# The routing stage of a two-layer attention and expert kernel in a new order

## The diff under test

Every normalised tile has its own place (`xng` with 16 tiles instead of 4), so nothing waits for a store or a transpose before a tile is normalised. Tiles 0 to 13 are normalised between the instructions of the last attention tiles. Transposes and gate products go by pairs of tiles, with 256 columns to a gate product; three transposes of pairs and two gate products stand inside the last two steps of the attention pipeline. The gate bias is added with the maximum on VectorE instead of in ScalarE's copy. The value blocks of the two batches have a buffer each (`VBD`), written with six wide copies instead of sixteen; output values use four PSUM banks instead of two. The order of keys, latent keys, rank, output values and routing products on TensorE is new. The routing products are in fp32r, with the weight split in two parts, made on GpSimd: 32 products of 120 columns (token, high part, low part; 40 columns each) instead of fp32 products of 78 columns.

```diff
-        xng = payload[:].rearrange("p t v c -> p (t v c)")[:, 0:RING * D].rearrange("p (r d) -> p r d", r=RING)
+        xng = over.enter_context(nc.sbuf_tensor("xng", [P, NT, D], F32))
+        payload = sb("payload", [P, TOP * NT, 3, NCW], F32R)
+        rowhot = sb("rowhot", [P, 2, 8, P], F32R)
+        VBD = (work0[:, 0:PADDED], vbd1[:])
+        WBANK = (2, 3, 0, 1)
...
# GpSimd
+                if 2 * i + u == NT - 1:
+                    pool.wait_ge(sA["s_ps"], NT)
+                    nc.gpsimd.memset(lg, 0.0).then_inc(sC["zero"], 1)
             pipeline(body)
             deviation_of(NT - 1)
-            nc.gpsimd.memset(lg, 0.0).then_inc(sC["zero"], 1)
-            nc.gpsimd.memset(work0[:], 0.0).then_inc(sC["zero"], 1)
+            pool.wait_ge(sB["xn_ready"], NT)
+            for b in range(B):
+                nc.gpsimd.memset(VBD[b], 0.0).then_inc(sC["zero"], 1)
...
+            pool.wait_ge(sB["weights"], 1)
+            for k in range(TOP):
+                for v in range(2):
+                    last = nc.gpsimd.tensor_tensor(payload[:, NT * k:NT * k + NT, 1 + v, :], chhot[:, NT * k:NT * k + NT],
+                                                   bcast(thl[:, v, k].bitcast(F32), 2, NCW), ALU.mult)
+                last.then_inc(sB["weights_in"], 1)
...
# VectorE
+            BEFORE = {NT - 1: (2, 6), NT: (10, 14)}
+            BEHIND = {NT - 2: (0, 2), NT - 1: (6, 10)}
...
+                if n in (NT - 1, NT):
+                    for m in range(*BEFORE[n]):
+                        normalise2(m)
...
+                if n in (NT - 2, NT - 1):
+                    for m in range(*BEHIND[n]):
+                        normalise2(m)
...
-            dve.wait_ge(sA["x1_kept"], NT)
-            dve.wait_ge(sC["zero"], 1)
-            for n in range(NT):
-                normalise2(n)
-                if n % 2 and n >= 5:
-                    tile_max((n - 5) // 2)
+            for b in range(B):
+                r = slice(GROW * b, GROW * b + E)
+                links[0] += 1
+                nc.vector.tensor_scalar(gmax[r], gmax[r], gb[r, 0:1], gb[r, 0:1], ALU.subtract, ALU.add).then_inc(sB["chain"], 1)
...
# TensorE
+            def gate(p):
+                pe.wait_ge(sB["xT_sb"], p + 1)
+                wait(pe, sB["lg_sb"], p - 1)
+                for k in range(DK):
+                    last = nc.tensor.matmul(ps[0:E, 2 + p % 2, 0:PAIR * P], gw[:, k, :], xnT2[:, p % 2, k, :], start=k == 0, stop=k == DK - 1)
+                last.then_inc(sB["lg_ps"], 1)
...
+                if n == NT - 1:
+                    pe.wait_ge(sA["sub_done"], 2 * NT)
+                    pe.wait_ge(w0_in, 144)
+                    transpose_pair(0)
+                if n == NT:
+                    transpose_pair(1)
+                    gate(0)
...
+                if n == NT:
+                    transpose_pair(2)
+                    gate(1)
...
+            for p in range(3, NPR):
+                transpose_pair(p)
+                gate(p - 1)
+            gate(NPR - 1)
...
-                    last = nc.tensor.matmul(ps[:, 6, 0:2 * NCH], rowhot[:, g % 2, q % 8], payload[:, q].rearrange("p v c -> p (v c)"),
+                    last = nc.tensor.matmul(ps[:, 6, 0:3 * NCW], rowhot[:, g % 2, q % 8], payload[:, q].rearrange("p v c -> p (v c)"),
...
-            for m in range(2):
+            for m in range(NJ):
                 output_values(0, m)
             route(0)
-            output_values(0, 2)
+            output_values(1, 0)
             route(1)
-            output_values(0, 3)
+            output_values(1, 1)
             route(2)
             route(3)
-            output_values(0, 4)
-            for m in range(NJ):
+            for m in range(2, NJ):
                 output_values(1, m)
```

More of the change, by code:

```diff
@@ L27 @@
 NCH = (TOP * B * S + E * (P - 1)) // P
+NCW = NCH + NCH % 2
 NSTR = 3
@@ L39 @@
 FMIN = float(np.finfo(np.float32).min)
-PAD = P + 2 * LK + P
+STRIDE = 2 * LK + P
+PADDED = P + NP2 * STRIDE + LK + 3
+PAIR = 2
+NPR = NT // PAIR
 VW1 = HD + 1
@@ L179, in build @@
         phase = ExitStack()
-        lg_all = sb("lg_all", [P, B, S])
-        lg = lg_all[0:GB, 0]
+        over = ExitStack()
+        xng = over.enter_context(nc.sbuf_tensor("xng", [P, NT, D], F32))
+        over.close()
+        over = ExitStack()
+        below = over.enter_context(nc.sbuf_tensor("below", [P, NT, LK], F32))
+        over.close()
+        payload = sb("payload", [P, TOP * NT, 3, NCW], F32R)
+        cmp8 = sb("cmp8", [P, NCH, E])
+        sb("to_kbd", [P, 4 * DK * D + DK * B * HC * LK + 2 * B * LK - DK * D - 3 * TOP * NT * NCW - NCH * E])
+        lg_all = sb("lg_all", [P, TOP * NT * NCW])
+        lg = lg_all[0:GB, 0:S]
+        chhot = lg_all[:].rearrange("p (t c) -> p t c", c=NCW)
         gpart = sb("gpart", [GB, TPB])
@@ L201, in build @@
         rc = sb("rc", [P, 2, TOP * NT])
-        rowhot = sb("rowhot", [P, 2, 8, P])
-        chhot = sb("chhot", [P, TOP * NT, NCH])
-        payload = sb("payload", [P, TOP * NT, 2, NCH])
-        xng = payload[:].rearrange("p t v c -> p (t v c)")[:, 0:RING * D].rearrange("p (r d) -> p r d", r=RING)
-        vsum = rowhot[:].rearrange("p g t q -> p (g t q)").rearrange("p (e d) -> p e d", e=E)
-        cmp8 = sb("cmp8", [P, NCH, E])
+        small = (TPB + GB + 2 * NT * E + TOP * NT + NT + TOP * NT * E + 2 + 2 * NT * E + 4 * E + E * E + 6 * TOP * NT)
+        sb("to_wq", [P, B * 2 * HC * LK - TOP * NT * NCW - small - 2 * E])
+        over = ExitStack()
+        xnT2 = over.enter_context(nc.sbuf_tensor("xnT2", [P, 2, DK, PAIR * P], F32))
+        over.close()
+        over = ExitStack()
+        vsum = over.enter_context(nc.sbuf_tensor("vsum", [P, E, D], F32))
+        over.close()
+        rowhot = sb("rowhot", [P, 2, 8, P], F32R)
+        thl = sb("thl", [P, 2, TOP, NT], F32R)
         ce = sb("ce", [P, NCH])
@@ L213, in build @@
         unit = sb("unit", [P, 2 * E])
+        over = ExitStack()
+        vbd1 = over.enter_context(nc.sbuf_tensor("vbd1", [P, PADDED], F32))
+        over.close()
         indT = sb("indT", [E, NT, P], F32R)
+        sb("rest_of_vbd1", [P, PADDED - NT * P])
         tri = sb("tri", [P, P])
@@ L388, in _, with store @@
                 sp.dma_start(wkr[:, 1, RD * a + half:RD * a + RD], io["L1_xattn_w_k_rope"][:, 0:half]).then_inc(c_w, 16)
+            def store(n):
+                b, j = tile_at(0, n)
+                sp.wait_ge(sB["xn_ready"], n + 1)
+                sp.dma_start(io["xn_dram"][P * (TPB * b + j):P * (TPB * b + j + 1), :], xng[:, n, :]).then_inc(stored[n % RING], 16)
+            for n in range(NT - 2):
+                store(n)
             sp.wait_ge(sA["x1_ready"], NT)
@@ L493, in _ @@
                     pool.wait_ge(sB["rowhot_used"], 4)
-                    nc.gpsimd.memset(vsum, 0.0).then_inc(sB["vsum_zero"], 1)
+                    nc.gpsimd.memset(vsum[:], 0.0).then_inc(sB["vsum_zero"], 1)
                 if it:
@@ L593, in _, with evac_xT2, evac_logits @@
             evac_q(0, 0)
+            def evac_xT2(p):
+                act.wait_ge(sB["xT_ps"], p + 1)
+                wait(act, sB["lg_ps"], p - 1)
+                nc.scalar.activation(xnT2[:, p % 2], ps[:, p % 2, :].rearrange("p (k q) -> p k q", k=DK), ACT.Copy).then_inc(sB["xT_sb"], 1)
+            def evac_logits(p):
+                act.wait_ge(sB["lg_ps"], p + 1)
+                if p == 0:
+                    act.wait_ge(sC["zero"], 1)
+                for b in range(B):
+                    last = nc.scalar.activation(lg[GROW * b:GROW * b + E, P * p:P * p + P], ps[0:E, 2 + p % 2, P * b:P * b + P], ACT.Copy)
+                last.then_inc(sB["lg_sb"], 1)
             def body(i, u):
@@ L634, in copies @@
                 nc.scalar.activation(dst, src, ACT.Copy, scale=scale).then_inc(sb_sem, 1)
[L636 to L656, removed]
+            evac_xT2(2)
+            evac_logits(1)
+            copies(sC["kvc_ps"], 1, kvcT, ps[0:DC, 5, 0:B * LK], sC["kvc_sb"])
+            for p in range(3, NPR):
+                evac_xT2(p)
+                evac_logits(p - 1)
+            evac_logits(NPR - 1)
             act.wait_ge(sB["chain"], GMAX)
@@ L672, in evac_values, with latent_keys @@
                         c, j = (2 * m + a) // NJ, (2 * m + a) % NJ
-                        last = nc.scalar.activation(vw[0:rows(j), b, c, j, :], ps[0:rows(j), m % 2, D * a:D * a + D], ACT.Copy)
+                        last = nc.scalar.activation(vw[0:rows(j), b, c, j, :], ps[0:rows(j), WBANK[(NJ * b + m) % 4], D * a:D * a + D], ACT.Copy)
                     last.then_inc(sC["vw_sb"], 1)
[L676 to L681, removed]
+            def latent_keys(g):
                 q0, a = 3 * (g // 2), g % 2
@@ L685, in _ @@
                        ps[0:DQ, g % 2, 0:nh * B * LK].rearrange("p (h b k) -> p h b k", h=nh, b=B), sC["a_sb"], scale=SCALE)
+            value_blocks(0)
+            for g, (q0, nq) in enumerate(QGROUPS):
```

(103 more changed lines are left out.)

125 lines of the change are left out of this document (58 added, 67 removed).

## The program it belongs to

```python
# x: (2, 1024, 256), 16 token tiles of 128; ctx: (2, 77, 256); 8 experts, top 2
x = x + xattn0(layernorm(x), ctx, ctx, Wq, bq, Wk, bk, Wv, bv, Wo, bo)

def ffn0(x, gate_w, gate_b, w1, b1, w2, b2, w3, b3):     # x is layernorm(x)
    logits = einsum('bsd,de->bse', x, gate_w) + gate_b
    probs = softmax(logits, axis=1)                      # over the 1024 tokens, not the experts
    vals, idx = top_k(probs, 2)
    h = relu(einsum('bsd,edo->ebso', x, w1) + b1)
    h = relu(einsum('ebso,eop->ebsp', h, w2) + b2)
    y = relu(einsum('ebso,eop->ebsp', h, w3) + b3)
    onehot = one_hot(idx, 8)
    w_tok = einsum('bske,bsk->bse', onehot, vals)
    v = einsum('ebso,bse->eo', y, w_tok)
    return einsum('bse,eo->bso', onehot.max(axis=2), v)

x = x + ffn0(layernorm(x), ...)
x = x + xattn1(layernorm(x), ctx, ...)   # kv_c = ctx @ w_kv_comp; keys and values of 16 heads from kv_c
x = x + ffn1(layernorm(x), ...)          # 8 experts, top 2
```

## The kernel as it stood

| what | value |
|---|---|
| median of 3 executions | 716.9 us |
| the profiled execution's own time | 718.28 us |
| its span in the profile | 716.5 us |
| TensorE (PE) busy | 658.1 us, 92% |
| VectorE (DVE) busy | 482.8 us, 67% |
| ScalarE (ACT) busy | 253.1 us, 35% |
| GpSimd (POOL) busy | 217.1 us, 30% |
| chain that ended last, on PE | 68% |
| last tile's attention result added (DVE) | starts at 146.34 us |
| first product of the expert loop | starts at 225.36 us |

### Its profile

The page is one execution under the profiler, slowest core; times in us unless marked ns, Lnnn a source line. Parts: engine busy times, 40 slices in busy tenths (PEclk is TensorE's granted clock), DMA queues, the critical chain, the costliest instruction groups (busy, mean ns, idle before and its releaser), DMA issues.

```text
span 716.5 us, 12740 instructions
## 1 busy us (share of the span) xinstructions
PE 658.1 (92%) x4387; PEld 579.1 (81%) x4387; DVE 482.8 (67%) x1243; ACT 253.1 (35%) x727; POOL 217.1 (30%) x272
## 2 busy tenths in 40 slices
PE   7599999879978999999987899999999996999997
PEld 6388988737766777777767899999999995888885
DVE  4867777544521666555558788787877875788885
ACT  1165655437233333333351233323333222233222
POOL 0522121130221312322105444544445445122121
PEclk9589999968589999999996999999999998999999
DMA  8970000021202111111130000000000000000000
GB/s 243 330 196 1 2 2 2 1 80 53 113 27 81 38 30 46 38 30 45 23 118 1 1 2 2 1 1 1 1 2 1 1 1 1 10 21 24 23 22 24
DMA packets 24468, 29.37 MB, mean 41 GB/s; under 512 B 4851, under 2 KB 22293, under 8 KB 23893
## 3 DMA queue, kind: packets, MB, share of 16 engines
q1 hardware_dynamic: 20421, 21.34, 9.7%
q0 software_dynamic: 1872, 5.11, 2.7%
q10 hardware_dynamic: 2112, 2.10, 0.9%
HBM read 24.35 MB, written 4.19 MB: 40 GB/s over the span
## 4 chain that ended last, share of the span: by engine, by line
PE 68%; DVE 5%; issue 4%; ACT 1%; POOL 1%; POOLq 0%; DVEq 0%; ACTq 0%
PE ps L1566 13%; PE ps L1738 11%; PE ps L1664 9%; PE ps L1642 8%; PE ps L1651 4%; PE ps L1559 4%; PE ps L1657 4%; PE ps L1520 3%; PE ps L1632 1%; PE ps L1528 1%; PE ps L1506 1%; PE ps L1449 1%; PE ps L1615 1%; PE ps L1746 1%; PE ps L1458 1%
## 5 line engine op out<-in xcount | busy, mean ns | idle before, releaser
L1566 PE MATMUL ps<-w,work 128*128 x468 | 120.4, 380 | 0.3 <-ACT work L694 0.3
L1033 DVE TENSOR_TENSOR work<-ps,b 128x256 f32<-128x256 f32 x117 | 49.6, 424 | 75.7 <-PE ps L1566 74.6
L1566 PEld LDWEIGHTS ps<-w,work 128*128 128x128 f32 x468 | 79.8, 190 | 6.7 <-issue 0.6
L1664 PE MATMUL ps<-krbd,rot 128*128 128x154 f32 x512 | 79.7, 300 | 0.0
L694 ACT ACTIVATE work<-ps 128x256 f32<-128x256 f32 x117 | 44.9, 384 | 94.2 <-PE ps L1559 94.2
L497 POOL DMA_INDIRECT lg_all<-xn_dram,tok_i x39 | 38.3, 983 | 122.2 <-PE ps L1559 89.9
L1664 PEld LDWEIGHTS ps<-krbd,rot 128*128 128x128 f32 x512 | 72.8, 195 | 0.1
L525 POOL TENSOR_TENSOR pc<-pc,pmax 128x616 f32<-128x616 f32 x32 | 38.9, 1217 | 56.7 <-DVE pmax L1157 56.7
L521 POOL TENSOR_TENSOR pc<-pc,psm 128x616 f32<-128x616 f32 x32 | 39.7, 1241 | 43.4 <-DVE psm L1165 43.4
L1642 PE MATMUL ps<-vw_hi,pcT_hi 128*128 128x256 f32 (+1 forms) x160 | 48.6, 304 | 0.0
L1642 PE MATMUL ps<-vw_lo,pcT_hi 128*128 128x256 f32 (+1 forms) x160 | 45.6, 285 | 0.0
(11 more groups left out here) (255 smaller groups left out, 1541.7 us busy)
## 6 DMA issues: line engine op xcount, KB each, us to landing
w<-in_L_ffn_w SPq DMA_DIRECT2D x6, 1024.0 KB
b<-in_L_ffn_b SPq DMA_DIRECT2D x3, 1024.0 KB, 4.8
x<-in_x ACTq DMA_DIRECT2D x4, 512.0 KB, 10.0
xn_dram<-payload SPq DMA_DIRECT2D x16, 128.0 KB, 1.7
we<-in_L_ffn_We SPq DMA_DIRECT2D x2, 1024.0 KB, 7.4
out<-y SPq DMA_DIRECT2D x16, 128.0 KB, 1.7
trig<-in_c_trig SPq DMA_DIRECT2D x1, 1024.0 KB, 11.3
b<-in_L_xattn_w_out SPq DMA_DIRECT2D x1, 1024.0 KB, 12.1
```

Of the source, the lines that this page charges most:

```text
L1033: nc.vector.tensor_tensor(h0[:, s], ps[:, s, D:2 * D], b0[:, l, bass.ds(e, 1), :].squeeze(1), ALU.add).then_inc(sB["l_sb"], 1)
L1566: last = nc.tensor.matmul(ps[:, s, D:2 * D], hT[:, s, m, :], w0[:, bass.ds(e, 1), l, m, :].squeeze(1), start=m == 0, stop=m == DK - 1)
L1664: last = nc.tensor.matmul(ps[:, g, 2 * LK * q:2 * LK * (q + 1)], rot[:, g, w, q, :], krbd[:, w, v].rearrange("p a k -> p (a k)"), start=Fa ...
```

## On the chip

Change in run time: -3.6%.

Four executions of each kernel: 717.19 us median before (716.18 to 718.33), 691.45 us after (690.05 to 693.28). The ratio is 0.9642, 95% interval 0.9615 to 0.9669. The profiled execution after took 690.05 us, its span is 688.2 us; before 718.28 us and 716.5 us. Beside two of the runs further down, one execution of the kernel before took 851.68 us at a mean clock of 0.72; it is in none of the times and ratios given here.

The account below looks back on a forecast made before the run. No single engine was taken to bound the serial stage of about 78 us: a memset gap, transposes and gate products, then TensorE's own work, partly at the lower clock. Gains less charges counted 18 us, giving 699 us, range 689 to 708.

Parts of the forecast that it names:

- the charge for a later end of the attention: Last attention tiles: work moved into them exceeds TensorE's free time, so attention ends about 1.5 us later.
- the best case: Whole serial stage between last attention tile and first expert product: 19 us less at best, 18 counted.
- The opening gap of the old stage: Start of the gate stage: TensorE busy 0.6 of 4.8 us, first normalised tile waiting for GpSimd's memset of the logits.
- A gate that ends near 160 instead of 169.6, 9.5 us won: Gate stage: normalising and three of eight pairs move into attention; the other five and six gate products cost about 11 us.
- 0.4 us for the gate bias in the serial chain: After the gate products: adding the bias on VectorE in the serial chain costs about 0.4 us.
- 4.5 us for the second batch's value blocks: Output values: early value blocks in a second buffer remove TensorE's 4.5 us stall before the second batch.
- 2 us for one-pass routing, as the columns grow from 78 to 120: Routing products: halving 64 passes of 0.11 us wins 2 us, not 3.5, because the moving side grows.
- GpSimd's new products would lie under other work: Before the routing products: GpSimd's new products lie under latent keys and output values; no size given.
- 1 us for keys in the waits and more banks: Behind the gate: keys placed in waits and four output banks instead of two give perhaps 1 us.
- 1.5 us for the clock in the stretch that ran at 0.50: Behind the gate: 16 us of work at clock 0.50 may partly run at the full level, counted as 1.5 us.
- Nothing for the expert loop: Expert loop after the serial stage: the prediction's sum has no term for a gain or loss there.
- The strongest way to the other side: Output values: small products keep TensorE at the lower clock; 20 us cost up to 18 more, kernel ending near 718.

## Afterwards

### Why the prediction held, and where its terms were off

The forecast was 699 us, faster by 18; measured were 691.45, faster by 25.7. The direction was right and so were most of the mechanisms, but four terms of the sum were too small, and the charge for a later end of the attention was not paid. The forecast called 19 us the best case and 28.3 us lie between the two profiled spans; the range, which reached down to 689, was wide enough to hold the time.

The main cause of the outcome is that TensorE's waits between the first attention and the expert loop were filled with useful work or taken away, the gate's above all, and that more of the work there runs at the full clock. From the last output product of the attention to the end of the last gate product it was 24.9 us and is 10.4; from the start of the rank products to the first expert product 45.2 and 29.4. With the gate put back behind the attention alone, the kernel took 700.7 us instead of 691.5 to 693.1, and the first of these stretches 18.7 us. The other 6.2 us down from 24.9 belong to what that run kept: a place for every tile, gate products by pairs, and memsets out of the way. They were not run one by one. In the traces of the kernel before and of that run the first transposes come 8.1 and 4.4 us after the last output product starts, and the transposes and gate products then take 16.8 and 14.4 us. The opening gap of the old stage had two parts: the forecast named the memset of the logits, over at 149.29 us; the other is that the first tile's normalising then took 2.45 us beside the memset of the value blocks, where the other tiles took 0.4.

Term by term:

- **A gate that ends near 160 instead of 169.6, 9.5 us won.** It ended at 155.3, and up to the last copied logits 13.6 us were won. Two steps failed. The forecast charged 1.5 us for a later end of the attention: the last attention sum starts at 146.10 us instead of 146.34, and 9.3 us behind the second to last transposes of an attention result instead of 9.1. Interleaving lengthens the last step, but the last output product takes 1.13 us instead of 2.07, because the clock no longer falls in that step's waits. And it costed the five pairs left at the rate of the old stage, 17.3 us for eight, so 11 us; they took 8.7, as a pair takes 1.55 us and not 2.16. The old stage began at the lower level, and even at the full level two single tiles took 1.83 us there.
- **0.4 us for the gate bias in the serial chain.** It was 0.6: from the last partial maximum to the softmax's scaling it is 2.8 us instead of 2.2.
- **4.5 us for the second batch's value blocks.** Right: the wait is gone. Putting late blocks and the old order of output values and routing back costs 5.3 to 5.6 us from the rank products to the loop, 3.3 of them one wait for the value blocks.
- **2 us for one-pass routing, as the columns grow from 78 to 120.** The routing products fell from 7.0 to 3.4 us: a pass takes 0.11 us with 120 columns in fp32r and with 78 in fp32. The columns were charged and cost nothing. With fp32 routing alone put back, the passes took 7.0 us again and the kernel 696.6 us. That GpSimd's new products would lie under other work held: TensorE did not wait ahead of the routing products; with late value blocks and the old order back it waited there for 0.74 and 0.53 us.
- **1 us for keys in the waits and more banks.** The softmax's products to the rank products take 6.9 us instead of 8.2, and the latent keys left behind the rank 4.5 instead of 7.5, as twelve of thirty-two passes now lie under VectorE's choice of the top two: 4.3 us in all. This was read from the traces and not run alone, and the first part is not clear of chance: in the six traces with the new order it took 6.7 to 9.0 us from the softmax's products to the rank products. In a second execution of the changed kernel the term is 3.3 us.
- **1.5 us for the clock in the stretch that ran at 0.50.** It was 4.8 us for the output values alone: 64 passes took 19.9 us and take 15.1 in the chain that ended last. In the kernel before they began at the lower level and met it again behind the stall for the value blocks (granted clock 0.53 from 214 to 218 us); now it is back at 1.00 before 178. How long the low stretch lasts varies too, by stretches of 2 us some 14 us in this execution and 17 in the second, and what shortened it was not tested.
- **Nothing for the expert loop.** From its first product to the end it takes 493.0 us instead of 491.1: its first products ran partly at the lower level (clock 0.75 from 195.2 to 202), which shows as 1.7 us over its first steps. The cause is open in part: with the gate put behind the attention, with fp32 routing and with late value blocks the first products ran at 1.00, and the loop still took 492.5 to 492.7 us.

Put together: 13.6 for the gate, less 0.6 for the chain, 4.5 + 3.6 + 4.3 + 4.8 behind it, less 1.85 in the loop, come to 28.3 us, the difference of the two spans. The medians differ by 25.7 us, since the profiled execution after was the fastest of its four and the one before lay above its median.

The clock is a cause of its own, and that was tested. In the kernel before, with nothing moved, two waits filled with products that nobody reads made it some 4 us faster (714.7 us beside 718.4; ratio 0.994, interval 0.990 to 0.998). With the gate behind the attention, filling the waits brought the granted clock from 142 to 156 us from 0.63 to 1.00, and the stretch to the last gate product from 18.7 to 15.8 us. So of the 8.3 us that the interleaving wins there, 2.9 are the clock and 5.4 the work moved; 1.4 us of the latter are paid ahead of it, in the longer last step of the attention.

The same product at two speeds, 2.07 and 1.13 us, fits two levels, 1.2 and 2.4 GHz. The Trainium skill, "TensorE: Matmul & The Clock Gate", Part 1, lists two states of the clock, half and full, and says that the moment of change varies between runs of one kernel. The traces agree: the ratio of the two durations is 0.55, and two executions of the changed kernel differ by 1.05 us from the softmax's products to the rank products with the same program.

The strongest way to the other side was that TensorE would stay at the lower level through the output values, near 718 us. It did not happen: they ran at clock 0.95 (174 to 193 us). Its price of up to 18 us was too high as well: the 64 passes took 19.9 us with some at the lower level already, and all of them at the 0.44 us of the first fourteen would be 28.2, an estimate of 8.3 us more than in the kernel before.

### What to carry to other kernels

Cost a wait of TensorE as its own length plus what the products behind it pay at half speed where the trace shows the clock down there (here one wait of 3.28 us left it at 1.00), and look for work that must be done anyway and can stand in it. Give a serial stage one buffer for each tile if there is room, so that the stage before can already fill it; here that was measured only together with pairs of tiles and moved memsets. Price products of few columns by the pass: here 78 fp32 columns and 120 fp32r columns cost the same 0.11 us.

### What was not expected of the hardware

The clock also fell while TensorE was hardly idle. The kernel before, then the one after, in stretches of 4 us:

```profile
core 0: us, PE busy (x), PEclk, DMA share, GB/s
...
174.00:178.00 4.00, 4.00 (x17) 0.50 0.00 0
178.00:182.00 4.00, 3.39 (x15) 0.50 0.00 0
182.00:186.00 4.00, 4.00 (x22) 0.50 0.00 0
```

```profile
core 0: us, PE busy (x), PEclk, DMA share, GB/s
...
158.00:162.00 4.00, 3.52 (x30) 1.00 0.02 6
162.00:166.00 4.00, 3.42 (x19) 0.54 0.00 0
166.00:170.00 4.00, 4.00 (x19) 0.50 0.00 0
```

In all eight traces the fall came within 4 us after the start of the softmax's products, whose moving side has 40 columns, behind products of 64 rows and a wait of some 0.48 us; the low clock lasted until the output values were under way, by stretches of 2 us 13 to 24 us of work with few waits. And with the value blocks late, a wait of 3.28 us passed at clock 1.00, where the kernel before fell to 0.61 and 0.53 in and behind one of 4.48 us. Stretches in which TensorE was busy all the time stand in these traces at 1.00 and at 0.50.

VectorE is held up by GpSimd. The normalising instructions of the kernel before, by their line; durations are shortest, median and longest, in ns:

```profile
L943 DVE TENSOR_SCALAR payload<-x,mv,rstd x16: 394/398/2453, 149.8 to 165.3; 128x256 f32<-128x256 f32 x16
```

The longest is the first, at 149.76 us: it ends at 152.21, just behind GpSimd's memset of 128x3280 (149.24 to 152.06). One instruction took six times its usual 0.40 us, and TensorE's first transposes waited for it. The one-hot products on VectorE, in the timeline of the kernel before and then of the one after, where GpSimd makes the weights' products beside them:

```profile
...
190.38 2.35 DVE L1015 TENSOR_TENSOR rowhot<-rc,iot 128x1024 f32<-128x1024 f32 x2
```

```profile
...
175.39 4.48 DVE L1075 TENSOR_TENSOR rowhot<-rc,iot 128x1024 fp32r<-128x1024 f32 x2
```

They took nearly twice as long, under other work. The fp32r type is not the reason: the two later ones of the same form, with GpSimd at rest, took 1.23 and 1.22 us, and 1.23 each in the kernel before. The Trainium skill, "GPSIMD Engine Reference", section 1, says that GpSimd shares its SBUF interfaces with VectorE and contends with some of its instructions. The traces agree: 2.45 us against 0.40, and 4.48 against 2.35. Of these two only the first lay on the path, in the kernel before. A third case lay on it in the kernel after: three VectorE instructions at the end of the choice of the top two took 0.43, 0.61 and 0.46 us beside GpSimd's rotary keys, and TensorE waited 0.58 us for the last. In the second execution of the same kernel the rotary keys came later, and the three took 0.29 us each.
